# Attention, adapter and feed-forward in one kernel: the adapter's output bias added by a TensorE product of four rows

**Profiler page.** The page is one execution under the profiler, slowest core; times in us unless marked ns, Lnnn a source line. Parts: engine busy times, 40 slices in busy tenths (PEclk is TensorE's granted clock), DMA queues, the critical chain, the costliest instruction groups (busy, mean ns, idle before and its releaser), DMA issues.

```text
span 2066.9 us, 29449 instructions
## 1 busy us (share of the span) xinstructions
PE 1744.5 (84%) x10699; PEld 888.9 (43%) x10702; DVE 1743.6 (84%) x1730; ACT 1705.6 (83%) x1842; POOL 1692.9 (82%) x723
## 2 busy tenths in 40 slices
PE   5678988999989888888898889889798888988764
PEld 4464534454445534543443444334344434443331
DVE  4348888998999889979899999999798988998748
ACT  0038899899999999989999999899888998998652
POOL 3027889888988999889989999899788997898558
PEclk9899999999999999989999999999998998999989
DMA  6421021221122213322222221222212221211246
GB/s 193 150 57 48 18 62 32 81 74 38 33 61 54 60 33 89 89 83 59 84 78 72 54 63 49 63 68 53 51 46 68 53 73 44 59 56 52 77 163 208
DMA packets 143260, 147.17 MB, mean 71 GB/s; under 512 B 28012, under 2 KB 94572, under 8 KB 142700
## 3 DMA queue, kind: packets, MB, share of 16 engines
q1 hardware_dynamic: 143116, 145.29, 24.8%
HBM read 54.28 MB, written 30.93 MB: 41 GB/s over the span
## 4 chain that ended last, share of the span: by engine, by line
PE 31%; ACT 24%; DVE 20%; issue 10%; POOL 8%; SPq 3%; DMA 2%; DVEq 0%; POOLq 0%; ACTq 0%
ACT yb L822 9%; DVE gb L1161 8%; ACT gb L787 7%; ACT yb L824 7%; DVE gb L1228 7%; PE sc L1004 6%; PE ov L982 6%; PE dn L982 5%; POOL yb L748 4%; PE it L916 3%; SPq L498 3%; PE it L900 3%; PE it L896 3%; POOL oT L781 2%; PE it L927 2%
## 5 line engine op out<-in xcount | busy, mean ns | idle before, releaser
L748 POOL TENSOR_TENSOR yb<-yb 128x1024 f32<-128x1024 f32 x544 | 1496.3, 2762 | 286.2 <-DVE gb L1228 269.0
L1228 DVE TENSOR_TENSOR gb<-sc,yb 128x1024 f32<-128x1024 f32 x544 | 662.4, 1218 | 159.3 <-ACT yb L824 154.7
L1161 DVE TENSOR_TENSOR gb<-gb,yb 128x1024 f32<-128x1024 f32 x544 | 764.4, 1405 | 1.3 <-POOL yb L748 1.1
L822 ACT ACTIVATE yb<-sc 128x1024 f32<-128x1024 f32 x544 | 550.3, 1012 | 171.3 <-PE sc L1004 85.4
L1004 PE MATMUL sc<-qmv,kst 128*128 128x512 f32 (+3 forms) x1280 | 467.9, 449 | 181.3 <-DVE gb L1228 165.8
L824 ACT ACTIVATE yb<-yb 128x1024 f32<-128x1024 f32 x544 | 575.7, 1058 | 17.3
L787 ACT ACTIVATE gb<-gb 128x1024 f32<-128x1024 f32 x544 | 566.3, 1041 | 0.0
L1004 PEld LDWEIGHTS sc<-qmv,kst 128*128 128x128 f32 x1280 | 225.1, 199 | 488.6 <-DVE gb L1228 343.8
L982 PE MATMUL ov<-gb,vv 128*32 128x512 f32 (+3 forms) x2560 | 318.3, 580 | 22.2 <-DVE den L1177 15.7
L982 PE MATMUL dn<-gb,ones 128*32 128x512 f32 (+3 forms) x2560 | 305.8, 560 | 0.0
L896 PE MATMUL it<-hT,wT 128*128 128x512 f32 x496 | 238.2, 598 | 2.7 <-ACT area L799 1.2
(11 more groups left out here) (119 smaller groups left out, 1128.4 us busy)
## 6 DMA issues: line engine op xcount, KB each, us to landing
qmv<-stage SPq DMA_DIRECT2D x384, 64.0 KB
kst<-stage SPq DMA_DIRECT2D x384, 64.0 KB
area<-in_x_dram SPq DMA_DIRECT2D x58, 256.0 KB, 2.8
out_dram<-oT SPq DMA_DIRECT2D x32, 256.0 KB, 3.2
wT<-wT_d SPq DMA_DIRECT2D x7, 768.0 KB, 4.4
h_d<-area SPq DMA_DIRECT2D x16, 256.0 KB, 2.6
hT<-h_d SPq DMA_DIRECT2D x4, 1024.0 KB, 6.3
o_d<-oT SPq DMA_DIRECT2D x4, 1024.0 KB, 4.5
```

Of the source, the lines that this page charges most:

```text
L748: pool.tensor_tensor(y, y, y, ALU.mult).then_inc(s_y2, 1)
L822: act.activation(yview(n), sc[:, n % SLOTS], ACT.Square).then_inc(s_s2, 1)
L1161: dve.tensor_tensor(gview(n), gview(n), yview(n), ALU.add).then_inc(s_num, 1)
L1228: dve.tensor_tensor(gview(n), sc[:, n % SLOTS], yview(n), ALU.mult).then_inc(s_g, 1)
```

**Starting point.**

- Median of the timed runs: 2075.36 us
- The profiled execution: its time, its span: 2068.65 us, 2066.9 us
- PE (TensorE) busy: 1744.5 us, 84%, 10699 instructions
- PEld (weight loads) busy: 888.9 us, 43%
- DVE (VectorE) busy: 1743.6 us, 84%
- ACT (ScalarE) busy: 1705.6 us, 83%
- POOL (GpSimd) busy: 1692.9 us, 82%, 723 instructions
- Mean granted TensorE clock: 0.947

**Task.**

```python
x = x + attention(cond(x))            # 16 heads, out @ w_out.T
# the adapter (cond2), weights chosen by a language id per batch
h = relu(einsum('bsh,bha->bsa', x, w1) + b1[language_ids][:, None, :])
adapted = einsum('bsa,bah->bsh', h, w2) + b2[language_ids][:, None, :]
y = x + adapted
normed = (y - mean(y)) * rsqrt(var(y) + LN_EPS)
z = normed * gamma + beta
out = x + int8_linear(z)
```

**Change tried.** GpSimd's job b2, which added the bias row (held in all 128 partitions) to the residual, is gone. The job w2 has two parts now: the product of `hid` and `w2` opens the accumulation in the bank, and a matmul with `heads` (4 x 128, ones in disjoint ranges of columns, so each token's column holds a single one) as weights and four rows of `b2row` as the moving operand closes it. VectorE then adds the bank to the residual as before, and waits itself for the residual's store where it waited for GpSimd. The planner gives w2 twice its former cost.

```diff
--- before.py
+++ after.py
@@ -79,12 +79,11 @@
 
     o = Job(("o", j), [0.86] * 4, (), start, end)
     rt = Job(("rt", j), [0.45], (o,), start, late, evac)
-    b2 = Job(("b2", j), [], (rt,), start, late, 0)
     a = Job(("a", j), [0.86], (rt,), start, late, evac)
-    w2 = Job(("w2", j), [0.86], (a, b2), start, late, evac)
+    w2 = Job(("w2", j), [0.86] * 2, (a,), start, late, evac)
     norm = Job(("norm", j), [], (w2,), start, late, 0)
     zt = Job(("zt", j), [0.45], (norm,), start, late, normed)
-    return [o, rt, b2, a, w2, norm, zt]
+    return [o, rt, a, w2, norm, zt]
 
 
 def woven(jobs_of, tiles, n=2):
@@ -383,7 +382,6 @@
         s_rec = sem("s_rec")
         s_row = sem("s_row")
         s_norm = sem("s_norm")
-        s_b2 = [sem(f"s_b2_{i}") for i in range(PLACES)]
         s_u = [sem(f"s_u_{i}") for i in range(PLACES)]
         s_rstd = [sem(f"s_rstd_{i}") for i in range(PLACES)]
         s_zst = [sem(f"s_zst_{i}") for i in range(PLACES)]
@@ -724,12 +722,7 @@
             def after(b, job, base):
                 what, j = job.name
                 a, m = place(b, j)
-                if what == "b2":
-                    pool.wait_ge(s_bw, 16 * 7 * (b + 1))
-                    pool.wait_ge(s_item, base + job.needs)
-                    pool.wait_ge(s_xst[a], 16 * (m + 1))
-                    pool.tensor_tensor(res[a], res[a], b2row, ALU.add).then_inc(s_b2[a], 1)
-                elif what == "norm":
+                if what == "norm":
                     pool.wait_ge(s_u[a], 4 * m + 3)
                     pool.tensor_tensor(rstd[:, a:a + 1], vare[:, a:a + 1], half[:, a:a + 1], ALU.pow).then_inc(s_rstd[a], 1)
                     pool.wait_ge(s_rstd[a], 2 * m + 1)
@@ -933,7 +926,10 @@
                     for k in range(KC):
                         r = pe.matmul(bank[:, 0:P], w1[:, k, :], resT[a][:, k, :], start=(k == 0), stop=(k == KC - 1))
                 elif what == "w2":
-                    r = pe.matmul(bank, hid[a], w2, start=True, stop=True)
+                    if part == 0:
+                        r = pe.matmul(bank, hid[a], w2, start=True, stop=False)
+                    else:
+                        r = pe.matmul(bank, heads[:, :], b2row[0:HG, :], start=False, stop=True)
                 return r
 
             def whole(bank, job, b, of, dve_base, act_base):
@@ -1099,7 +1095,7 @@
                     dve.wait_ge(s_res[a], 16 * (m + 1))
                     dve.tensor_tensor(res[a], src, res[a], ALU.add).then_inc(s_evac, 1)
                 elif what == "w2":
-                    dve.wait_ge(s_b2[a], m + 1)
+                    dve.wait_ge(s_xst[a], 16 * (m + 1))
                     dve.tensor_tensor(res[a], src, res[a], ALU.add).then_inc(s_evac, 1)
                     dve.wait_ge(s_evac, done)
                     dve.bn_stats(stats[:, a, :], res[a]).then_inc(s_u[a], 1)
```

**Outcome.** Slower: a run takes 0.51% more time than it did.

The changed kernel takes 2088.45 us (median of nine runs, 2081.6 to 2092.13), the kernel before 2076.01 us beside it: a ratio of 1.0051, 95% interval 1.0039 to 1.0064. It is 12.4 us slower.

A forecast was written before the change was run, and what follows sets the result against it. The prediction took no engine alone as the limit, with VectorE, ScalarE, GpSimd and TensorE all nearly busy. It summed +5 + 1 - 7 to about -1 us, giving 2074 us, no measurable change, between 2060 and 2088 us.

The forecast's parts named there:

- GpSimd's 44.1 us give back 7 us: Last four head groups: removing 26 GpSimd additions saves 3.5 us by chain share, about as much again through VectorE's earlier additions.
- the 3.5 us of the weighting: GpSimd's 44.1 us of removed additions, times its 8% share of the chain that ended last: 3.5 us saved.
- The products between the pairs cost 5 us: Last four head groups: 26 added TensorE products between attention pairs cost 8 us by chain share, put at 5 us.
- the weighting by TensorE's share of the chain (8 us): 26 added products of 1.0 us each, times TensorE's 31% share of the chain: 8 us slower.
- the 3 us taken off it for TensorE's waits for VectorE: Score weights wait 76.1 us for VectorE from 1100 to 1450 us, so part of 8 us falls idle, leaving 5 us.
- the net of the swap between the pairs: Last four head groups, 26 tiles: added TensorE products at +5 us against removed GpSimd additions at -7 us.
- In the closing tiles w2 doubles: +0.9 us: Six tiles after the last groups: the w2 product, 0.88 us on the chain, doubles, adding 0.9 us.
- The strongest way to the slower side: Extra products delay scores in every tile, pairs never catch up: 23 us less 4 us, 2094 or 2085 us; slower 0.31.

**Why the prediction was wrong.**

The main cause is a step that the prediction did not take: it read the change as the same program with one instruction moved. But the change also tells the planner that w2 costs twice as much, and so it moves other instructions too: in the last group the w2 jobs of tiles 3, 5, 7 and 9 move back by 5 to 8 pairs. Tile 9 then has its projection, transpose and first product at pairs 60 to 62, where each waits for the one before, and TensorE stands 5.2 us in one wait while the pairs behind it run dry: its first product needs ScalarE's copy of the transposed tile, and that copy needs VectorE to be done with tile 7 in the same buffer. The kernel before with this order and nothing else changed took 2085.41 us against 2074.44 us, the ratio of 1.0051 that the full change shows. Without any bias the new order costs 12.8 us (2076.65 against 2063.84 us). In the traces the cost lies in the last ten pairs: from GpSimd's square of pair 58 to the end of the pairs it is 34.2 us in the kernel before and 36.7 to 37.0 us in the four other kernels with the old order in the last group, but 45.9 to 47.9 us in the three with the new one. The granted clock does not make this difference: its mean there is 0.80 to 0.83 with the new order and 0.81 to 0.86 in those four. A diff that shows a cost of a job in a plan has to be worked through the plan: that was possible before any run.

The order is not the whole account. With the product but every job at its old place the kernel took 2082.99 us, still 8.6 us over the kernel before, and with the old order in the last group alone 2085.25 us. The closing tiles, below, are the second step that failed.

**GpSimd's 44.1 us give back 7 us.** Missed by half. With the order of before and neither form of the bias the kernel takes 2063.84 us, 0.9932 of the kernel before (0.9913 to 0.9951), 10.6 us less by the medians and 14 us by the ratio. The weighting was too low. The prediction read the chain as holding one such addition, 2.22 us; the chain of the kernel before holds four, 8.1 us together, which alone is more than the 3.5 us of the weighting. The other three:

```profile
1780.42 2.37 POOL area L731
...
1813.72 1.23 POOL area L731
...
1817.75 2.27 POOL area L731
```

GpSimd's work may also lengthen VectorE's; how much of the gain comes that way was not measured. VectorE's sum over two tiles in memory, of the ring of pairs, took 764.4 us before and 738.4 us in the changed kernel, for the same 544 operations. The Trainium skill, page "SBUF — State Buffer", section "SBUF: two separate sides", says that GpSimd and a VectorE operation with two inputs in SBUF exclude each other on a shared pair of ports; the trace agrees, as such a VectorE operation takes 1.2 us as a rule and up to 2.9 us.

**The products between the pairs cost 5 us.** Missed by half as well: 26 products there, with the closing tiles left on GpSimd, took 2074.03 us against 2063.84 us without bias, 10 us. The duration was right (about 1.05 us for a product in the chain, foretold 0.9 to 1.2). Of some 27 us of added work 10 us reached the time: the weighting by TensorE's share of the chain (8 us) was near, and the 3 us taken off it for TensorE's waits for VectorE were not there. The Trainium skill, page "TensorE: Matmul & The Clock Gate", section "LDWEIGHTS (loading the stationary operand)", says that a load's time goes by its columns and not by its rows; the trace nearly agrees, with 182 ns for the four rows and 190 ns for the 128 rows of w2.

The two misses are of opposite sign and nearly cancel. So it was luck that the net of the swap between the pairs, forecast as 2 us less, was right: that kernel is at 0.9984 of the kernel before (0.9969 to 1.0000).

**In the closing tiles w2 doubles: +0.9 us.** Missed: with every job at its old place the closing products cost 9 us (2082.99 us with them, 2074.03 us with GpSimd's addition in the closing tiles). This step counted one product where six stand in a row. TensorE issues all six w2 jobs before the first transpose back. Before, they took 5.1 us and the transposes followed GpSimd's norms one by one, so that ScalarE's last steps overlapped them. After, the six take 12.4 us, the transposes wait in TensorE's queue behind them though the first norms are done, and ScalarE's 24 steps, 8.5 us, come one after the other at the end of the chain. The chain of the changed kernel (start, us):

```profile
1995.26 0.86 PE it L930 x2
1996.12 1.05 PE it L932 x2
1997.17 1.06 PE it L930 x2
...
2006.65 1.05 PE sc L932 x2
2007.71 1.06 PE it L873 x4
...
2008.79 8.50 ACT gb L798 x24
```

The closing stretch grew from 45.6 to 51.7 us, and the rest up to the end shrank from 71.8 to 68.8 us. In the chain that rest is shorter because the time in which GpSimd waits for nothing that the profile shows, around its reduction over the partitions, went from 1.91 and 8.73 us to 0.17 and 7.31 us; why was not tested. It does so in every kernel here with the longer closing stretch. Net +3 us in these two traces, not +0.9.

**Where the 12.4 us come from, then:** the new order 11.0 us (by its own run), the closing tiles about 3 us, the swap between the pairs -3 to 0 us. The parts do not add up: the order alone costs 11.0 us, the product alone 8.6 us and both together 12.4 us, and with the order of before the closing products cost 9 us and not 3.

The clock accounts for most of that difference. In the trace of that kernel (all products, order of before), and in that of the kernel with the old order in the last group only, TensorE is busy without a break from the first closing projection on, and after 32.9 us its granted clock falls from 1.00 to 0.50 for 15.8 us, so that the closing stretch takes 59.1 us. In the changed kernel the clock was at 0.61 in the 8.3 us before that stretch, and then TensorE was busy for 41.4 us at 0.99 to 1.00, the 12.4 us of the closing products included. The clock fell there too, but just behind the last closing product: from 2007.7 to 2012.0 us TensorE is still busy throughout and the mean is 0.61. So the fall struck most of the closing products in one order and missed them in the other. The closing stretch is 7.4 us longer where it struck, near the 7.9 us that half the clock costs in 15.8 us. The Trainium skill, page "TensorE: Matmul & The Clock Gate", section "The HAM clock gate (the 'warmup' mystery)", gives the two levels of 1.2 and 2.4 GHz and puts the lower one down to an idle engine; these traces agree on the levels, but not on the reason, as the engine had been busy for 32.9 us when the clock fell. The windows of the changed kernel:

```profile
1958.00:1966.30 8.30, 5.35 (x49) 2.24 (x49) 4.03 (x3) 0.42 (x1) 1.82 (x1) 0.61 0.00 0
...
1995.30:2007.70 12.40, 12.40 (x25) 3.31 (x24) 8.61 (x20) 0.36 (x1) 6.46 (x13) 1.00 0.00 0
2007.70:2012.00 4.30, 4.30 (x25) 4.14 (x24) 2.68 (x6) 3.21 (x10) 3.00 (x6) 0.61 0.09 27
```

Columns: the window, its length, then busy time of TensorE, its weight loads, VectorE, ScalarE and GpSimd with their instructions, the granted clock, the share and rate of DMA.

**The strongest way to the slower side** was named as extra products that stand in front of the scores, 2085 to 2094 us. The time fell into that span by luck, for another reason: the order without the products gives 2085.41 us, and the products between the pairs cost 10 us and not 23.

What stays open: what makes the clock fall within busy work, and how often it strikes the closing products. It was seen in one profiled execution of each kernel, in which the ends of the products are modelled. The medians of twelve executions each fit it: 9.0 us between the kernels with and without the closing products in the old order, against 10.2 us from the start of the closing stretch to the end in the two traces. And of the 9 to 11 us that the new order adds to the last ten pairs, the one wait is 5.2 us; the rest was not followed up.

**What to carry to other kernels.**

If a schedule is computed from estimated costs, run the planner on the changed costs and compare the two orders, above all where deadlines are near: a cost of 0.86 more per tile moved tiles by up to eight pairs and cost as much as the full change. Time the two sides of a swap apart, each against a kernel that has neither, since a net near zero hid a gain of 10.6 us and a cost of 10.2 us. In a tail in which one engine issues a phase for all tiles, count the added work once per tile and ask what waits behind the phase.

**What the runs showed of the hardware.**

- TensorE's granted clock fell to half in the middle of unbroken work: 32.9 us busy at 1.00, then 15.8 us busy at 0.50 (16.0 us in a second kernel with the same closing work); products went from 1.05 to 2.0 us. In the changed kernel 41.4 us of such work ran at 0.99 to 1.00, and the clock fell just behind it, with TensorE still busy: 0.61 over the next 4.3 us.
- A float32 product with a contraction over 4 rows takes as long as one over 128: 640 against 601 ns a record, 512 columns each.
- Taking 32 additions of 512 columns from GpSimd, 21 of them at 1.3 us and 11 at 2.3 to 2.4 us, shortened the kernel by 0.68% (0.49 to 0.87%), though GpSimd held only 8% of the chain.
